# Late K groups on ScalarE beside head 0's score maxima, and w3 bank by bank at its ends, in a fused attention and FFN layer

## The diff under test

It reorders the projections: V blocks 4 to 7 and the first K group of blocks 4 to 7 run early, and the other 28 K groups of these blocks are spread over head 0's maxima in place of the 32 V groups. ScalarE copies them out. K and Q leave SBUF in quads of four groups through six smaller buffers; head 2 is loaded during head 0's maxima. `LAG` grows from `NP1 + 4` to `NP1 + 5`. In w3 the first four and the last four of the 32 contraction chunks of a half run bank by bank, the middle ones chunk by chunk as before, and each bank is copied out when its own signal comes. ScalarE's copy of the maxima row moves behind the Exps of its step. Weights and buffers move to other addresses in SBUF, with the waits of the ring slots to match.

```diff
--- before.py
+++ after.py
@@ -43,13 +43,15 @@
     def v(j):
         return [("V", j, i) for i in range(8)]
 
-    return (k(0) + k(1) + v(0) + v(1) + k(2) + v(2) + k(3) + v(3) + q(0) + k(4) + k(5) + q(1)
-            + k(6) + q(2) + k(7) + q(3) + v(4) + v(5) + v(6) + v(7))
+    first = [("K", j, 0) for j in range(4, 8)]
+    rest = [("K", j, oc) for oc in range(1, 8) for j in range(4, 8)]
+    return (k(0) + k(1) + v(0) + v(1) + k(2) + v(2) + k(3) + v(3) + q(0) + v(4) + q(1) + v(5)
+            + q(2) + first + q(3) + v(6) + v(7) + rest)
 
 
 QKV = _projections()
 NQKV = len(QKV)
-NLATE = 32
+NLATE = 28
 NEARLY = NQKV - NLATE
 
 
@@ -58,11 +60,22 @@
     if g == 0:
         return 0
     if g <= 40:
-        return 6 + 21 * g // 40
-    return min(NLATE, 29 + g - 41)
-
-
-KQ_BLOCKS = [(kind, j) for kind, j, oc in QKV if kind != "V" and oc == 0]
+        return 2 + 20 * g // 40
+    return min(NLATE, 24 + g - 41)
+
+
+KQ_GROUPS = [group for group in QKV if group[0] != "V"]
+QUADS = [KQ_GROUPS[4 * m:4 * m + 4] for m in range(len(KQ_GROUPS) // 4)]
+NEARLY_QUADS = (len(KQ_GROUPS) - NLATE) // 4
+
+
+def quad_slot(m):
+    return m % 4 if m < NEARLY_QUADS else (0, 1, 4, 5)[(m - NEARLY_QUADS) % 4]
+
+
+def quads_before(m, slot=None):
+    slot = quad_slot(m) if slot is None else slot
+    return sum(1 for i in range(m) if quad_slot(i) == slot)
 
 
 def kq_done(g):
@@ -100,7 +113,7 @@
 P1 = _maxima()
 P2 = _units()
 NP1, NP2 = len(P1), len(P2)
-LAG = NP1 + 4
+LAG = NP1 + 5
 STEPS = NP1 * H + LAG
 NPT = 8
 LAST_OF_J = [max(i for i, u in enumerate(P2) if u[0] == J) for J in range(4)]
...
@@ -469,15 +487,14 @@
                 mm = e.matmul(bank(g % 8), lhs, rhs, start=(c == 0), stop=(c == 7))
             mm.then_inc(qkv_mm, 1)
 
-        def v_group(v):
+        def late_group(v):
             _, j, i = QKV[NEARLY + v]
             if v < 4:
-                evicted(NEARLY - 4 + v)
+                evicted(NEARLY - 8 + v)
             else:
-                e.wait_ge(v_ev, v_done(NEARLY + v - 3))
+                evicted(NEARLY + v - 4)
             for c in range(8):
-                mm = e.matmul(bank(4 + v % 4), xb[j % 4][:, c, 128 * (i // 2):128 * (i // 2) + 128],
-                              Wv[:, c, 512 * (i % 2):512 * (i % 2) + 512],
+                mm = e.matmul(bank(4 + v % 4), Wk[:, c, 128 * i:128 * i + 128], xb[j % 4][:, c, :],
                               start=(c == 0), stop=(c == 7))
             mm.then_inc(qkv_mm, 1)
 
...
@@ -681,34 +698,47 @@
                     product(hr, A22, b, False, Tb[:, T4])
             last = 32 * p + 31
             e.wait_ge(b12_ld, 16 * (p + 1))
+            def w3_x(t, c):
+                if c < 16:
+                    x = Ra[:, B11, c] if t < 4 else Tb[:, T2, c]
+                else:
+                    x = Ra[:, B21 if t < 4 else B22, c - 16]
+                return x[:, 128 * (t % 4):128 * (t % 4) + 128]
+
             for nh in range(2):
                 for i in range(4 if p == 1 and nh == 1 else 8):
                     w = ready(("w3", p, nh, i)).rearrange("p (c m) -> p c m", m=512)
-                    for c4 in range(4):
-                        c = 4 * i + c4
-                        if nh == 0 and c == 15:
-                            e.wait_ge(gl_ok, 4 * last + 4)
-                        for t in (6, 7, 0, 1, 2, 3, 5, 4):
-                            if nh == 0 and c == 0:
-                                if t == 0:
-                                    e.wait_ge(cc, 5 * last)
-                                    e.wait_ge(gl_ok, 4 * last)
-                                elif t == 3:
-                                    e.wait_ge(gl_ok, 4 * last + 3)
-                                elif t == 5:
-                                    e.wait_ge(cc, 5 * last + 2)
-                                elif t == 4:
-                                    e.wait_ge(cc, 5 * last + 5)
-                            if nh == 1 and c == 0:
+                    if i == 0:
+                        for t in (6, 7, 0, 1, 2, 3, 5, 4) if nh == 0 else range(8):
+                            if nh == 0 and t == 0:
+                                e.wait_ge(cc, 5 * last)
+                                e.wait_ge(gl_ok, 4 * last)
+                            elif nh == 0 and t == 3:
+                                e.wait_ge(gl_ok, 4 * last + 3)
+                            elif nh == 0 and t == 5:
+                                e.wait_ge(cc, 5 * last + 2)
+                            elif nh == 0 and t == 4:
+                                e.wait_ge(cc, 5 * last + 5)
+                            if nh == 1:
                                 e.wait_ge(zd if t % 2 == 0 else za, 8 * p + t // 2 + 1)
-                            if c < 16:
-                                x = Ra[:, B11, c] if t < 4 else Tb[:, T2, c]
-                            else:
-                                x = Ra[:, B21 if t < 4 else B22, c - 16]
-                            t4 = t % 4
-                            mm = e.matmul(bank(t), x[:, 128 * t4:128 * t4 + 128], w[:, c4, :],
-                                          start=(c == 0), stop=(c == 31))
-                    mm.then_inc(pm, 1)
+                            for c in range(4):
+                                mm = e.matmul(bank(t), w3_x(t, c), w[:, c, :],
+                                              start=(c == 0), stop=False)
+                        mm.then_inc(pm, 1)
+                    elif i == 7:
+                        for t in range(8):
+                            for c in range(28, 32):
+                                mm = e.matmul(bank(t), w3_x(t, c), w[:, c - 28, :],
+                                              start=False, stop=(c == 31))
+                            mm.then_inc(wt if t < 7 else pm, 1)
+                    else:
+                        for c in range(4 * i, 4 * i + 4):
+                            if nh == 0 and c == 15:
+                                e.wait_ge(gl_ok, 4 * last + 4)
+                            for t in range(8):
+                                mm = e.matmul(bank(t), w3_x(t, c), w[:, c % 4, :],
+                                              start=False, stop=False)
+                        mm.then_inc(pm, 1)
         for t in range(8):
             for c in range(16, 32):
                 w = ready(("w3", 1, 1, c // 4)).rearrange("p (c m) -> p c m", m=512)
@@ -719,30 +749,32 @@
 
     def act(e):
         e.wait_ge(const_in, 16 * 7)
-        for g, (kind, j, oc) in enumerate(QKV):
-            if kind == "V":
-                continue
-            kb = KQ_BLOCKS.index((kind, j))
-            if kb >= 2 and oc == 0:
-                e.wait_ge(kq_st[kb % 2], 32 * (kb // 2))
-            if kind == "Q" and j == 0 and oc == 0:
-                e.wait_ge(bqs_ok, 1)
-                e.wait_ge(sbc_in, 16)
+        def keep(g):
+            kind, j, oc = QKV[g]
+            q = kq_done(g)
+            m = q // 4
+            slot = quad_slot(m)
+            if q % 4 == 0 and quads_before(m):
+                e.wait_ge(kq_st[slot], 16 * quads_before(m))
             e.wait_ge(qkv_mm, g + 1)
             if kind == "K":
-                e.activation(kst[kb % 2][:, oc, :], bank(g % 8), ACT.Identity,
-                             bias=bk_sb[:, oc:oc + 1], scale=1.0).then_inc(kq_ev, 1)
+                e.activation(kst[slot][:, q % 4, :], bank(4 + (g - NEARLY) % 4 if g >= NEARLY else g % 8),
+                             ACT.Identity, bias=bk_sb[:, oc:oc + 1], scale=1.0).then_inc(kq_ev, 1)
             else:
-                e.activation(kst[kb % 2][:, oc, :], bank(g % 8), ACT.Identity,
+                if j == 0 and oc == 0:
+                    e.wait_ge(bqs_ok, 1)
+                    e.wait_ge(sbc_in, 16)
+                e.activation(kst[slot][:, q % 4, :], bank(g % 8), ACT.Identity,
                              bias=bq_s[:, oc:oc + 1], scale=sbc[:, 0:1]).then_inc(kq_ev, 1)
 
+        for g in range(NEARLY):
+            if QKV[g][0] != "V":
+                keep(g)
+
         for g in range(STEPS + 2):
-            if g % NP1 == 1 and g > NP1 and g // NP1 <= H:
-                h = g // NP1 - 1
-                e.wait_ge(mt_mm, h + 1)
-                if h > 0:
-                    e.wait_ge(head_in[(h - 1) % 3], 80 * ((h - 1) // 3 + 1))
-                e.copy(mrow[:], psum_bf[0:16, 1024 * 3:1024 * 3 + 128]).then_inc(mrow_ok, 1)
+            if g < LAG:
+                for v in range(late(g), late(g + 1)):
+                    keep(NEARLY + v)
             if LAG <= g < STEPS:
                 h, st = (g - LAG) // NP1, (g - LAG) % NP1
                 for i in range(AT[st], AT[st + 1]):
@@ -753,6 +785,12 @@
                         e.wait_ge(pv_mm, ti - NPT + 1)
                     e.activation(PT[ti % NPT][:, q0:512], bank(4 + ti % 3, off=q0, n=512 - q0),
                                  ACT.Exp).then_inc(pt_ok, 1)
+            if g % NP1 == 1 and g > NP1 and g // NP1 <= H:
```

(89 more changed lines are left out.)

## What the kernel has to compute

```python
# x: (4, 4096, 1024); 16 heads of 64
qkv = x @ W_attn + b_attn
q, k, v = jnp.split(qkv, 3, axis=-1)
att = jnp.einsum('bqhd,bkhd->bhqk', q, k) * scale / temperature
att = jnp.where(causal, att + slopes * rel, -jnp.inf)
y = jnp.einsum('bhqk,bkhd->bqhd', softmax(att), v) @ W_proj + b_proj
x = layernorm(x + y)
h = silu(einsum(x, w1) * s1) * (einsum(x, w2) * s2)   # hidden size 4096
h = gelu(einsum(h, h1) * t1)
h = gelu(einsum(h, h2) * t2)
x = layernorm(x + einsum(h, w3) * s3)
```

## The kernel as it stood

| | |
|---|---|
| Time, median of three | 3420.6 us |
| Profiled execution, its time / span of its slowest core (core 7) | 3423.22 us / 3421.7 us |
| Spans of the eight cores | 3395.1 to 3421.7 us |
| TensorE (PE) busy | 3325.3 us, 97% |
| VectorE (DVE) busy | 1651.7 us, 48% |
| ScalarE (ACT) busy | 1090.6 us, 32% |

### Profiler output for the unedited kernel

One profiled execution on the slowest core, in us unless ns is written; L12 is line 12 of the kernel. 1 busy time (PEld: TensorE's weight loads), 2 busy tenths in 40 slices (PEclk: granted clock), 3 DMA queues, 4 the chain that ended last, 5 costly groups with the idle time before them and its releaser, 6 DMA issues.

```text
span 3421.7 us, 49183 instructions; the slowest of 8 cores (3395.1 to 3421.7 us)
## 1 busy us (share of the span) xinstructions
PE 3325.3 (97%) x15952; PEld 1527.8 (45%) x15952; DVE 1651.7 (48%) x2412; ACT 1090.6 (32%) x1916; POOL 428.1 (13%) x674
## 2 busy tenths in 40 slices
PE   7999999999999999999999999999999999999998
PEld 3444444444444444444444444444444444444443
DVE  2108788888885544444533333135454444333313
ACT  1230777777777421111111111022211111111101
POOL 1000122221012311000000000111100000000010
PEclk9999899999999999999999999999999999999999
DMA  9632022211102854456576555945446567655582
GB/s 162 125 97 70 30 71 71 64 25 34 29 23 56 215 101 80 78 102 118 100 178 111 94 90 97 197 74 124 78 70 118 105 111 152 134 86 101 85 178 68
DMA packets 143870, 333.56 MB, mean 97 GB/s; under 512 B 14279, under 2 KB 72776, under 8 KB 139788
## 3 DMA queue, kind: packets, MB, share of 16 engines
q0 software_dynamic: 89120, 213.79, 39.4%
q1 hardware_dynamic: 54508, 116.62, 10.6%
HBM read 479.20 MB, written 56.62 MB: 157 GB/s over the span
## 4 chain that ended last, share of the span: by engine, by line
PE 89%; DVE 4%; DMA 3%; issue 2%; ACT 1%; POOL 0%; DVEq 0%; SPq 0%; ACTq 0%; POOLq 0%
PE ps L620 43%; PE ps L649 13%; PE ps L521 6%; PE ps L556 6%; PE ps L495 6%; PE ps L709 6%; PE ps L469 6%; DVE Mparts L948 2%; DMA Wv<-W_attn 1%; PE ps L570 1%; DMA Tb<-T_scr 1%; PE ps L479 1%; PE ps L716 1%; DMA T_scr<-tst 0%; DVE mdump L941 0%
## 5 line engine op out<-in xcount | busy, mean ns | idle before, releaser
L620 PE MATMUL ps<-Tb,ring 128*128 128x512 bf16 x4096 | 909.2, 380 | 13.2 <-DMA Tb<-T_scr 9.6
L620 PEld LDWEIGHTS ps<-Tb,ring 128*128 128x128 bf16 x4096 | 401.2, 98 | 500.0 <-issue 19.9
L754 ACT ACTIVATE PT<-ps 128x512 bf16<-128x512 f32 (+1 forms) x1088 | 570.7, 584 | 152.8 <-PE ps L521 115.2
L948 DVE TENSOR_REDUCE Mparts<-ps 128x1 f32<-128x1024 f32 x384 | 464.7, 1222 | 76.4 <-PE ps L556 69.1
L649 PE MATMUL ps<-x2fm_p,ring 128*128 128x512 bf16 x2048 | 443.0, 379 | 0.9 <-DVE zb L1069 0.9
L556 PE MATMUL ps<-Kh,Qh 68*128 68x512 bf16 (+1 forms) x1152 | 343.1, 372 | 23.9 <-DVE Mparts L948 18.6
L521 PE MATMUL ps<-Qh,Kh 68*128 68x512 bf16 (+7 forms) x1280 | 350.0, 345 | 8.8 <-ACT PT L754 7.6
L620 PE MATMUL ps<-Rb,ring 128*128 128x512 bf16 x1536 | 342.0, 379 | 0.0
L620 PE MATMUL ps<-Ra,ring 128*128 128x512 bf16 x1536 | 342.0, 379 | 0.0
L495 PE MATMUL ps<-PT,V_all 128*65 128x512 bf16 (+12 forms) x1280 | 325.3, 346 | 3.1 <-ACT yst L769 1.2
L1184 DVE TENSOR_TENSOR u_t<-ps,p_t 128x512 f32<-128x512 f32 x64 | 44.2, 691 | 573.8 <-ACT p_t L855 573.8
(11 more groups left out here) (150 smaller groups left out, 2678.6 us busy)
## 6 DMA issues: line engine op xcount, KB each, us to landing
ring<-h1q POOLq DMA_DIRECT2D x128, 512.0 KB, 7.5
ring<-h2q POOLq DMA_DIRECT2D x128, 512.0 KB, 6.3
ring<-w1q POOLq DMA_DIRECT2D x64, 256.0 KB, 4.4
ring<-w2q POOLq DMA_DIRECT2D x64, 256.0 KB, 5.2
ring<-w3T POOLq DMA_DIRECT2D x32, 512.0 KB, 13.2
T_scr<-tst SPq DMA_DIRECT2D x30, 512.0 KB, 4.7
Tb<-T_scr SPq DMA_DIRECT2D x8, 1920.0 KB, 22.0
K_scr<-kst SPq DMA_DIRECT2D x16, 512.0 KB, 5.4
```

The costliest lines, as they stand in the source:

```text
L620: mm = e.matmul(bank(b), w[:, c, :], xT[:, c, :], start=(first and c == 0), stop=(c == 15), skip_group_check=not first)
L754: e.activation(PT[ti % NPT][:, q0:512], bank(4 + ti % 3, off=q0, n=512 - q0), ACT.Exp).then_inc(pt_ok, 1)
L948: e.reduce_max(Mparts[:, j, chn:chn + 1], bank(2 * (g % 2), n=width), axis=AX.X).then_inc(p1_red, 1)
```

## Forecast, written ahead of the run

The prediction took TensorE, busy 97% of the span, as the bound nearly everywhere. Gaps of 4.8 + 6.7 us less about 0.5 gave 11 us and 3409.6 us; 5 us of clock gave 3404 us, range 3392 to 3416.

## Timing with the edit

The kernel now needs 0.65% less time.

The changed kernel took 3408.03 us, the median of 13 runs, beside 3421.98 us of the kernel before; the ratio is 0.9935 with a 95% interval of 0.991 to 0.996. That is 14 to 31 us less. The ratio compares fast runs alone and leaves out four of the 13 runs of the changed kernel, in which the cores of one die ran long at a lower clock; the median of the other nine is 3399.9 us.

The account below looks back on a forecast made before the run.

Parts of the forecast that it names:

- the sum behind it: Whole kernel: 4.8 us (head 0's maxima) + 6.7 (w3's ends), less about 0.5, so 11 us; then 5 us of clock.
- Head 0's maxima give 4.8 us, since VectorE is nearly full there.: Head 0's maxima: late V copies leave VectorE; TensorE's waits of 2.1 and 1.2 us for reductions and 1.5 for loads go.
- The step later costs 0.5 us.: Start of the second pass: one more step in which only the second pass runs costs about 0.5 us.
- w3's ends give 6.7 us.: Ends of w3: bank by bank, TensorE's waits of 5.8 us for emptied banks and the gate's 0.9 us go.
- With the gaps closed the clock falls on fewer cores, 5 us back.: Behind head 0's maxima: clock falls on fewer cores, not none; 5 us counted of core 7's 15 us lost.
- the 11 us counted: Head 0's maxima and w3's ends, 11.5 us, less about 0.5 us for the added step, giving 3409.6 us.
- The way to a slower kernel: Denser stretch, second pass a step later: clock falls longer on more cores, another 15 us against 11, 3425 us; slower 0.04.

## Afterwards

### Why the prediction came out right, and which of its steps did not

The time fell as forecast, clear of 0.3%, to 3408 us, inside the range of 3392 to 3416 us. That the forecast of 3404 us came so close is in good part luck: the sum behind it was off in four terms and left out a fifth, and they partly cancelled.

The main cause of the gain is that TensorE's gaps closed in three places, w3's ends and the offset of the second pass above all. The cores with an undisturbed clock (a mean granted clock of 0.995 or more) went from 3404.65 to 3379.8 us, 24.9 us less:
- w3 bank by bank at its ends: 10.2 us when done alone.
- The second pass (transposed scores, Exp, product with V) one step later: 9.3 us in the span of these cores. With this one number changed and nothing else, the stretch from the first transposed scores to the output projection fell from 764.5 to 755.3 us and TensorE's wait for long reductions from 19.4 to 7.0 us, while head 0's maxima ahead of it took 67.0 us in place of 65.4: 7.6 us less in the two together. With the offset alone undone in the whole change, that wait was 19.1 us again and the two stretches were 11.2 us longer.
- ScalarE's copy of the maxima row behind the Exps: about 3.4 us (754.5 against 751.1 us in attention), and K groups for V groups beside head 0's maxima: 2.8 us in that stretch (67.0 against 64.2 us at the same offset) and about 0.7 us behind it. The swap was not run alone; with the early offset, swap and new order together were worth 3.3 us in place of 6.9 (826.6 against 829.9 us in the two stretches).

With 7.6 us for the offset these sum to 24.7 us, and 24.9 were measured.

Step by step:
- "Head 0's maxima give 4.8 us, since VectorE is nearly full there." VectorE was busy for 59.5 of the 65.4 us, so the reading was right, and so was the direction; the size was not: the swap of K for V gave 2.8 us of that stretch. VectorE then had slack (44.8 of 64.2 us), but TensorE still waited 2.2 us for it in five places on each of three cores looked at, one of them of 1.1 us where the second pass begins.
- "The step later costs 0.5 us." This step failed, with the wrong sign. It counted only the added step, which alone did cost 1.6 us in head 0's stretch. The row of 51 waits, 19.4 us over the whole span, stood in the trace of before, and only 6 of them lay beside head 0; the other 45 recur, three a head over fifteen heads, and depend, as far as the rows of one head show, on which tile of one pass meets which reduction of the other. A change of the offset re-pairs them all, fifteen times over.
- "w3's ends give 6.7 us." Right mechanism, undersized: 10.2 us. The rows of waits leave out the time between matmuls that were each held back a little, and the profile counts that as busy: behind one of the waits ten matmuls took 3.5 us where ten of the changed kernel take 2.2 us. The rest of the difference was not located.
- The new place of ScalarE's copy of the maxima row was not counted at all; it gave 3.4 us.
- "With the gaps closed the clock falls on fewer cores, 5 us back." This failed. Measured as the slowest core's span over the median of the cores of the same run with an undisturbed clock, the clock took 11.6 us from a run before (23 runs) and 18.8 us after (9 runs). A core at 0.991 or less was in 8 of 23 runs before and in 8 of 9 after. So some 7 us of the 24.9 were lost again on the slowest core, and the forecast of 3404 us came close because a gain twice as large as the 11 us counted met a clock that fell more often, not less. The 23 runs of before are not the ones that stood beside the 9, so a part of the 7 us can lie in the chip.
- The way to a slower kernel, a deeper fall of the clock on more cores, did happen in part, but against 24.9 us and not 11.

What makes the clock fall, and why it hits one core and not its neighbour with the same waits, was not settled; no run was made for it. The runs made for other questions give a hint: a core at 0.991 or less was in 3 of 6 with the offset alone, 3 of 6 with w3 alone, 3 of 8 with both and 3 of 6 of the whole change with the early offset, where before on that chip had 5 of 17; on another chip, where before had 3 of 6, it was in 3 of 4 with offset, w3 and the new order of the row copy, and in 4 of 5 of the whole change with the old order. These are too few to name one part of the change.

### What to carry to other kernels

Where two software-pipelined passes share an engine, the offset between them is a tuning parameter of its own: try it a step later or earlier (only a later one was tried here) and read the recurring waits of one period, since some 0.5 us a head became 8 us. Add up the stretches on both sides of the boundary that an offset moves, or its gain is overstated. Before a change's gain is summed, ask of every constant that it touches which steady-state pairing it shifts, not only what it does at the ends. And where a bank is handed over, compare the start times of the matmuls behind the wait with the undisturbed rate; the listed wait is the lower bound.

### What the hardware showed

A single wait of about a microsecond was followed by half clock for some 53 us. Windows of core 3 of after (window and its length, then PE, PEld, DVE, ACT and POOL busy in us, the granted clock, the DMA share and GB/s):

```profile
322.00:326.00 4.00, 2.88 (x18) 1.40 (x17) 2.68 (x6) 1.28 (x2) 0.00 (x0) 1.00 0.30 102
326.00:328.00 2.00, 1.94 (x13) 0.93 (x11) 1.71 (x3) 1.86 (x4) 0.00 (x0) 0.79 0.35 57
328.00:330.00 2.00, 2.00 (x8) 0.93 (x7) 1.22 (x1) 0.37 (x2) 0.00 (x0) 0.50 0.24 70
...
340.00:360.00 20.00, 20.00 (x59) 8.39 (x58) 9.35 (x12) 8.89 (x18) 1.12 (x2) 0.50 0.06 22
360.00:380.00 20.00, 20.00 (x60) 8.55 (x59) 9.71 (x12) 9.22 (x18) 1.10 (x2) 0.50 0.01 1
380.00:400.00 20.00, 19.45 (x104) 9.58 (x103) 15.92 (x24) 14.39 (x28) 1.10 (x2) 0.96 0.09 22
```

Its timeline at that place:

```profile
325.18 0.59 PE L573 MATMUL ps<-Kh,Qh 68*128 68x512 bf16 x2 [1.12 <-DVE Mparts L989]
```

The granted clock is 1.00 (2.4 GHz) through the wait of 1.12 us and 0.50 (1.2 GHz) from 328 us on, with TensorE busy all the while, until about 381 us. It costs this core about 27 us of its 3406.4, half of the time at half clock. Core 6 of the same execution has a wait of 1.1 us at the same step and kept 1.00, so the wait by itself does not decide. In the kernel before, core 5 has a wait of 1.04 us at the same place and kept 1.00, and core 7 fell there too. The Trainium skill, TensorE: Matmul & The Clock Gate, section "HAM oscillation", puts the falls in the kernel it describes down to long waits for a DMA; by that rule there should be none here, and the trace does not agree, since the wait of 1.12 us, for VectorE, is the only one of this core listed from 315 to 334 us. Its section "A second HAM failure mode: psum-queue depth-cycling" has a kernel where frequent short idle times between groups of matmuls make the clock waver between its two levels. The trace agrees only in part: the idle times ahead of the fall were short here too, but the clock fell once and came back once.
